# Turned outputs in PSUM, eight slots of masked outputs, and three reorderings in an AdaLN block with expert attention

**Trace summary.** How to read it: one execution, slowest core, us unless ns; L and a number is a source line. 1 busy time by engine, 2 the same in 40 slices (tenths; PEclk the granted TensorE clock), 3 DMA queues, 4 the chain that set the end, 5 groups by cost and what they waited for, 6 DMA issues and landing times.

```text
span 963.4 us, 19327 instructions
## 1 busy us (share of the span) xinstructions
PE 925.1 (96%) x8056; PEld 679.9 (71%) x8056; DVE 702.7 (73%) x1467; ACT 400.1 (42%) x515; POOL 239.8 (25%) x351
## 2 busy tenths in 40 slices
PE   6499999999999999999999999999999999999997
PEld 5377788875567778885547878887555777888643
DVE  5679777757778877756787887766667887774763
ACT  3252477532043357743015337764202434774100
POOL 3610444310101244430010234441001123443000
PEclk9699999999999999999999999999999999999999
DMA  9490000020319000030038400003020900002000
GB/s 262 128 2 1 1 3 2 21 70 1 110 22 2 1 2 3 3 89 1 1 110 24 1 1 2 3 2 89 1 87 19 6 1 1 3 2 68 23 1 22
DMA packets 51225, 28.69 MB, mean 30 GB/s; under 512 B 35137, under 2 KB 47810, under 8 KB 50498
## 3 DMA queue, kind: packets, MB, share of 16 engines
q1 hardware_dynamic: 50994, 27.06, 24.3%
q10 hardware_dynamic: 144, 0.39, 0.2%
HBM read 22.99 MB, written 4.33 MB: 28 GB/s over the span
## 4 chain that ended last, share of the span: by engine, by line
PE 89%; DVE 4%; issue 2%; ACT 2%; POOL 1%; DMA 0%; SPq 0%; DVEq 0%; ACTq 0%; POOLq 0%
PE PS L1218 23%; PE PS L1120 15%; PE PS L1139 15%; PE PS L1087 8%; PE PS L1158 5%; PE PS L1160 5%; PE PS L1159 5%; PE PS L1060 5%; PE PS L964 4%; DVE v_sb L811 3%; ACT p_sb L606 1%; PE PS L981 1%; POOL v_lo L407 1%; PE PS L996 1%; PE PS L1006 1%
## 5 line engine op out<-in xcount | busy, mean ns | idle before, releaser
L786 DVE CUSTOM_DVE_ANT_0 PS<-PS,causal_row 128x640 f32<-128x640 f32 (+7 forms) x256 | 192.4, 774 | 81.8 <-PE PS L1087 81.4
L1218 PE MATMUL PS<-qk,o_w 128*128 128x512 f32 x512 | 226.8, 594 | 0.2 <-DVE o_sb L831 0.2
L606 ACT ACTIVATE p_sb<-PS 128x768 f32<-128x768 f32 (+7 forms) x256 | 155.7, 649 | 158.2 <-PE PS L1120 157.7
L1218 PEld LDWEIGHTS PS<-qk,o_w 128*128 128x128 f32 x512 | 94.5, 190 | 107.1 <-issue 103.3
L811 DVE COPY_PREDICATED v_sb<-p_sb,PS 128x512 f32<-128x512 uint32 x224 | 152.9, 739 | 18.2 <-PE PS L1160 15.4
L1139 PE MATMUL PS<-v_sb,p_sb 128*64 128x65 f32 x4608 | 156.6, 224 | 0.0
L1139 PEld LDWEIGHTS PS<-v_sb,p_sb 128*64 128x64 f32 x4608 | 142.7, 138 | 18.4 <-issue 11.9
L427 POOL TENSOR_SCALAR_AFFINE_SELECT p_sb<-p_sb 128x128 f32<-128x128 f32 x256 | 91.4, 368 | 202.5 <-ACT p_sb L606 200.6
L1120 PE MATMUL PS<-q_hl,k_hh 128*128 128x512 f32 (+3 forms) x384 | 119.0, 364 | 6.9 <-ACT p_sb L606 3.6
L874 DVE SCALAR_TENSOR_TENSOR qk<-k_hh,qk 128x1024 f32<-128x1024 f32 x96 | 113.7, 1221 | 12.7 <-PE PS L1218 7.4
L1087 PE MATMUL PS<-k_hh,q_hl 128*128 128x512 f32 (+3 forms) x384 | 105.9, 360 | 3.3 <-issue 3.3
(11 more groups left out here) (140 smaller groups left out, 968.1 us busy)
## 6 DMA issues: line engine op xcount, KB each, us to landing
k_hh<-sel_rows SPq DMA_DIRECT2D x24, 256.0 KB, 5.1
v_lo<-v_lower SPq DMA_DIRECT2D x3, 2048.0 KB, 8.0
x_sb<-x SPq DMA_DIRECT2D x4, 512.0 KB, 4.9
qk<-v_exp SPq DMA_DIRECT2D x1, 2048.0 KB, 9.4
o_w<-o_exp SPq DMA_DIRECT2D x4, 512.0 KB, 13.5
v_lower<-v_lo SPq DMA_DIRECT2D x1, 2048.0 KB, 6.3
q_hl<-sel_rows SPq DMA_DIRECT2D x8, 256.0 KB, 3.9
out<-v_sb SPq DMA_DIRECT2D x4, 512.0 KB, 3.3
```

The costliest lines, as they stand in the source:

```text
L606: nc.scalar.activation(p_sb[:, h % 2, P_AT[j]:P_AT[j + 1]], src, ACT.Exp, scale=SCALE).then_inc(prob_ready, 1)
L786: v.tensor_tensor_reduce(keys_of, keys_of, causal_row[:, N - 128 * (t + 1):N], 1.0, -3e38, ALU.add, ALU.max, m8[:, h % 2, t:t + 1]).then_i ...
L1218: last = mm(bank(i), o_w[:, n, :], z[:, n % Z_SLOTS, i * 512:(i + 1) * 512], start=n == 0, stop=n == HP * E - 1)
```

**Starting point.**

| what | value |
|---|---|
| median of 3 runs | 964.51 us (963.97 to 965.35) |
| profiled execution, its own time | 965.14 us |
| its span | 963.4 us |
| TensorE busy | 925.1 us (96%) |
| VectorE busy | 702.7 us (73%) |
| ScalarE busy | 400.1 us (42%) |
| GpSimd busy | 239.8 us (25%) |
| chain that ended last, TensorE's share | 89% |
| TensorE idle ahead of maxima, nothing named | 3.3 us, 4 times, 0.8 at most |
| TensorE idle ahead of scores, nothing named | 1.9 us, 4 times, 0.5 at most |
| VectorE idle for a slot of masked outputs | 7.4 us, 15 times |
| VectorE idle for a copied pair of turned outputs | 4.8 us, 2 times |

**Task.**

```python
h = _layernorm(x) * (1 + cb) + sb
q = (h @ w_q) ; k = (h @ w_k)                       # 8 heads of 64
gates = sigmoid(h @ w_gate)                          # 8 experts a head
sel = argmax(gates) ; gm = one_hot(sel) * gates
values = einsum('bhne,ehdk,bnd->bhnk', gm, value_experts, h)
attn = softmax(causal(q * SCALE @ k.T))
out = attn @ values
out = einsum('bhne,ehkd,bhnk->bhnd', gm, output_experts, out).sum(heads)
x = x + gb * out
```

**Modification.**

- Turned outputs of pair p stand in PSUM banks 2 and 3 (p even) or 4 and 5 (p odd). VectorE reads them there, and ScalarE no longer copies them. The second pair is turned right behind the first, ahead of the outputs of head 7; the third and fourth are turned behind products 8 and 16 (before, the second to fourth stood behind products 2, 10 and 18).
- The SBUF place of the copies becomes two more slots of masked outputs (8, not 6).
- In head 7's pass, four tiles of head 6's outputs stand ahead of the first scores, not three, and the later ones move up by one.
- The rows of chosen experts are loaded only when row 7 has landed.
- The first maximum of head 0 stands behind product 10 of the values (before: 8), the second behind 13 (before: 12).

```diff
--- before.py
+++ after.py
@@ -42,8 +42,8 @@
 )
 SECOND_ORDER = HEAD_ORDER
 LAST_ORDER = (
-    ("values", (0, 1, 2)), ("score", (0, 1)), ("values", (3,)), ("score", (2, 3)), ("values", (4,)), ("score", (4, 5)),
-    ("values", (5,)), ("score", (6, 7)), ("values", (6, 7)),
+    ("values", (0, 1, 2, 3)), ("score", (0, 1)), ("values", (4,)), ("score", (2, 3)), ("values", (5,)), ("score", (4, 5)),
+    ("values", (6,)), ("score", (6, 7)), ("values", (7,)),
 )
 FIRST_ORDER = (
     ("max", (4,)), ("score", (0, 1)), ("max", (5,)), ("score", (2,)), ("max", (6,)), ("score", (3,)), ("max", (7,)),
@@ -55,13 +55,13 @@
 PICKS = [sum(e > 0 for _, e in VALUE_ORDER[:n]) for n in range(T * E + 1)]
 
 PROJECTED = {2: 2, 5: 3, 15: 4, 26: 5, 37: 6, 46: 7}
-VALUES_MAX = {8: 0, 12: 1, 16: 2, 20: 3, 24: 4, 28: 5, 32: 6, 37: 7}
+VALUES_MAX = {10: 0, 13: 1, 16: 2, 20: 3, 24: 4, 28: 5, 32: 6, 37: 7}
 VALUES_ROW = 43
 VALUES_MAX_2 = {47: 0, 49: 1, 53: 2, 57: 3}
 
 P_AT = [128 * (T * j - j * (j - 1) // 2) for j in range(T + 1)]
 
-Z_SLOTS = 6
+Z_SLOTS = 8
 
 
 def adaln_block(nc, x, w_qk_t, b_q, b_k, lepe_w, lepe_b, w_q, w_k, w_gate, v_exp, o_exp, c_t, w_mod, consts, out):
@@ -185,7 +185,6 @@
         sel_ready = sem("sel_ready", 1)
         sel_stored = sem("sel_stored", 16 * H)
         oT_ps = sem("oT_ps", HP)
-        oT_ready = sem("oT_ready", HP)
         selB_in = [sem(f"selB_in_{p}", 32) for p in range(HP)]
         z_ready = sem("z_ready", HP * E)
         z_used = sem("z_used", HP * E)
@@ -263,7 +262,7 @@
         q_hm, k_l1 = sb("q_hm", [128, 2, N], f32r), sb("k_l1", [128, 2, N], f32r)
 
         spread_all = qk[:, :, :, :].rearrange("p a h n -> p (a h) n")
-        z, oT = spread_all[:, 0:Z_SLOTS], spread_all[:, Z_SLOTS:8]
+        z = spread_all[:, 0:Z_SLOTS]
         wmod_sb, sign_sb = spread_all[:, 7, 0:6 * C], spread_all[:, 6, 0:2 * B].rearrange("p (m b) -> p m b", b=B)
         v_once = spread_all[:, 2:6].rearrange("p h n -> p (h n)").rearrange("p (e n) -> p e n", e=E)
         w_once = spread_all[:, 1, N - H * K:N], spread_all[:, 6, B * C:B * C + H * K]
@@ -302,6 +301,9 @@
         def chosen(p):
 
             return q_hl[:, 2, :] if p == 0 else k_hh[:, (p + 1) % 3, :]
+
+        def turned(p):
+            return bank(2 + 2 * (p % 2), 2)
 
         def value_slot(n):
             return bank((n + 1) % 4)
@@ -370,6 +372,7 @@
                     sp.dma_start(q_hm[other(h).start:other(h).start + 1, h % 2, :].bitcast(f32),
                                  mrow[:, h % 2, :].bitcast(f32)).then_inc(maxrow_in, 16)
                 sp.wait_ge(sel_stored, upto(sel_stored, 16 * H))
+                sp.wait_ge(maxrow_in, upto(maxrow_in, 16 * H))
                 sp.wait_ge(score_ps, upto(score_ps, T * (H - 2)))
                 spread_experts(0)
                 spread_experts(1)
@@ -535,13 +538,6 @@
             def gate_exp():
                 act.wait_ge(top_ready, upto(top_ready, 1))
                 nc.scalar.activation(gate[:], top[:], ACT.Exp, scale=-1.0).then_inc(topexp_ready, 1)
-
-            def copied(p):
-
-                act.wait_ge(oT_ps, upto(oT_ps, p + 1))
-                if p >= 2:
-                    act.wait_ge(z_ready, upto(z_ready, E * (p - 1)))
-                nc.scalar.activation(oT[:, p % 2, :], bank(2, 2), ACT.Copy).then_inc(oT_ready, 1)
 
             def batch(last):
                 def upper_parts(h, step):
@@ -608,14 +604,14 @@
                         if n == 3 and 3 <= h + 2 < H:
                             upper_parts(h + 2, 2)
 
-                for what in (copied, 0), modulated, h_natural, exp_keys, (copied, 1), exp_queries, (copied, 2), \
-                        (copied, 3), modulated_2:
-                    if isinstance(what, tuple):
-                        what[0](what[1])
-                    elif not last:
-                        upto.ahead = 1
-                        what()
-                        upto.ahead = 0
+                if not last:
+                    upto.ahead = 1
+                    modulated()
+                    h_natural()
+                    exp_keys()
+                    exp_queries()
+                    modulated_2()
+                    upto.ahead = 0
                 act.wait_ge(z_used, upto(z_used, HP * E))
                 act.wait_ge(gb_ready, upto(gb_ready, 1))
                 nc.scalar.activation(yT, bank(0, 2), ACT.Copy, scale=gb_sb[:]).then_inc(yT_ready, 1)
@@ -867,11 +863,11 @@
                 for n in range(HP * E):
                     p, e = divmod(n, E)
                     if e == 0:
-                        dve.wait_ge(oT_ready, upto(oT_ready, p + 1))
+                        dve.wait_ge(oT_ps, upto(oT_ps, p + 1))
                         dve.wait_ge(selB_in[p], upto(selB_in[p], 32))
                     if n >= Z_SLOTS:
                         dve.wait_ge(z_used, upto(z_used, n - Z_SLOTS + 1))
-                    v.scalar_tensor_tensor(z[:, n % Z_SLOTS, :], chosen(p).bitcast(f32), float(e), oT[:, p % 2, :],
+                    v.scalar_tensor_tensor(z[:, n % Z_SLOTS, :], chosen(p).bitcast(f32), float(e), turned(p),
                                            ALU.is_equal, ALU.mult).then_inc(z_ready, 1)
                     if n == 2:
                         heads_out(H - 1, 1)
@@ -1190,13 +1186,15 @@
 
                 def turn_pair(p):
 
-                    if p:
-                        pe.wait_ge(oT_ready, upto(oT_ready, p))
+                    if p >= 2:
+                        pe.wait_ge(z_ready, upto(z_ready, E * (p - 1)))
                     pe.wait_ge(o_ready, upto(o_ready, 4 * (p + 1)))
-                    transpose_tiles(2, lambda t: o_sb[:, t, 2 * p:2 * p + 2, :].rearrange("p h k -> p (h k)"), oT_ps)
+                    transpose_tiles(2 + 2 * (p % 2), lambda t: o_sb[:, t, 2 * p:2 * p + 2, :].rearrange("p h k -> p (h k)"),
+                                    oT_ps)
 
                 pe.wait_ge(prob_ready, upto(prob_ready, T * H))
                 turn_pair(0)
+                turn_pair(1)
                 for n in range(4):
                     av_tile(H - 1, n)
                 if not last_batch:
@@ -1218,7 +1216,7 @@
                         last = mm(bank(i), o_w[:, n, :], z[:, n % Z_SLOTS, i * 512:(i + 1) * 512],
                                   start=n == 0, stop=n == HP * E - 1)
                     last.then_inc(z_used, 1)
-                    if e == 2 and p + 1 < HP:
+                    if n in (E, 2 * E):
                         turn_pair(p + 1)
                     if n == 0:
                         pe.wait_ge(o_ready, upto(o_ready, 2 * H))
```

**After the run.** Change in run time: -0.32%.

The changed kernel takes 961.79 us, median of 7 runs (961.19 to 962.67), against 964.73 us for the kernel before on the same chip (7 runs, 963.97 to 965.96). The ratio is 0.9968, 95% interval 0.9958 to 0.9978: 2.9 us less. The profiled execution of the changed kernel has a span of 960.7 us, 2.7 us under that of before.

What follows compares the result with a forecast made beforehand. TensorE, busy for 96% of the span, was taken to bound the kernel. Four batches times (0.6 us for the maxima + 0.5 us for head 7) made 4.4 us, from 964.5 to 960.1 us, range 958.2 to 962.8.

Steps and rivals of the forecast that it cites:

- two waits in each of four batches: TensorE's waits ahead of head 0's first maximum (0.81 us) and in head 7 (0.58 and 0.57 us idle) get filled.
- The maxima: Head 0's first maximum: two products of about 0.70 us fill TensorE's 0.81 us wait; gain 0.6 us a batch, not 0.8.
- Head 7: Start of head 7: a fourth tile, about 0.7 us, ahead of the first score covers TensorE's idle time; gain 0.5 us a batch.
- the step that failed: Head 7's new order: the fourth tile covers the 0.47 us wait for row 7's load, longer tiles precede the next scores.
- The early second turn: Second turn moved ahead of head 7's last outputs: the same work earlier, no gain counted.
- The way to a slower kernel: Values: VectorE stays behind after the moved maximum, TensorE waits 1.1 us more a batch; near 968 us, chance of slower 0.03.
- the copies which leave ScalarE and the two more slots: Masked products: four copies of about 1.0 us leave ScalarE, two slots come; no gain, TensorE busy for all 70.40 us.
- VectorE loses nothing by reading PSUM: VectorE's same form reads PSUM in 1224 ns against 1221 ns from SBUF, so nothing is lost.
- The later loads of experts: Loads of the rows of experts, started later, have some 9 us in hand; no gain or loss counted.

**Why the kernel became faster, and where the prediction missed.**

The main cause is that two waits of TensorE, the engine that bounds the kernel, were filled with work that it had to do anyway. One is the wait ahead of head 0's first maximum, 0.8 us a batch: with those two maxima moved alone the kernel took 963.14 us instead of 964.91 us, ratio 0.9985. The other stands in the pass of head 7, 0.5 us a batch ahead of its first scores, and filling it needs two parts of this change together: the new order of outputs and scores, and the second pair turned early. With the new order and the early turn alone, and with ScalarE's copies, six slots, old maxima and old loads, it took 963.07 us instead of 964.69 us, ratio 0.9987. The two ratios make 2.7 us and the two differences of medians 3.4 us, for 2.9 us measured for the whole change; each part is known to about 0.9 us.

That TensorE bounds the kernel and that the gain comes from two waits in each of four batches was right. The prediction had 960.1 us, a gain of 4.4 us; the time was 961.79 us, a gain of 2.9 us. By the two traces 1.67 us came from the values (1.39 us in the last three batches), for 2.4 us forecast, and 1.32 us from head 7, for 2.0 us.

The maxima were given 0.6 us a batch: 0.8 us of wait, less a new wait for VectorE, which reads the moved maximum later. The new wait is there, 0.30 us in each batch, in the place that was named, and the gain is 0.42 to 0.50 us in the last three batches, in the trace of the maxima alone 0.19 to 0.37 us. The mechanism held and the size was too large, which the prediction's own figures show: a reading that ends near 295.5 us, for a bank asked for near 295.1 us, costs 0.4 us, and 0.8 less 0.4 is 0.4 us, not 0.6.

Head 7 was given 0.5 us a batch, because a fourth tile of outputs ahead of the first scores would cover the wait for row 7's load. It measured 0.29 to 0.35 us. Two things were left out. One bears on the size: the fourth tile itself waits for GpSimd's mask of head 6, so that of 0.48 us of idle time 0.13 us came back. The order as such is worth 0.28 us, as the last batch shows, which has no next one to prepare (19.01 us for 19.29 with the order alone); where the remaining 0.07 us went is not shown.

The other is the step that failed: it looked only at that wait. With the new order alone the wait for row 7 went as foreseen, but the kernel became slower, 966.20 us against 964.91 us, ratio 1.0015 (1.0006 to 1.0024). Work put ahead of the last scores delays what hangs on them: exponential, mask, GpSimd's inverse deviation of the next batch, VectorE's normalised tiles; and TensorE, with less work left, then waited inside its turning of those tiles, 2.03 us for 1.22. That this wait was the loss is shown: with the deviation computed ahead of head 7's masks instead, the same order took 963.19 us against 964.69 us, ratio 0.9982, and the turning 1.02 us.

The early second turn was called the same work earlier, with no effect. That was wrong too. It is 0.87 us of work in just the place where TensorE would otherwise wait: with it added to the new order the turning of the normalised tiles took 1.16 us, not 2.03. In this change the order pays only because of it, so that head 7 gained at all was luck as far as the prediction goes. With the turned outputs, the early turn and the slots, but the old order, head 7 of the second batch, less the moved turn, took 18.41 us for 18.60, as the turning of the tiles took 1.02 us and not 1.22; with the whole change it took 18.25 us. The time of that kernel with the old order can't be told from no change (ratio 0.9994, 0.9985 to 1.0003).

The way to a slower kernel that the prediction named did not come: the values became shorter in every batch, and TensorE's wait for VectorE's picks behind the values is 1.0 us in all both before and after. Its price was also rounded down, as four times 1.1 us from 964.5 us is 968.9 us, not 968.

That the copies which leave ScalarE and the two more slots bring nothing was right as far as the runs can tell: the kernel with both, the early turn and the old order had the ratio 0.9994. TensorE was busy in all of the 70.4 us of the masked products before, and is after; ScalarE, which loses 16 copies of 1.0 us, was busy for 42% of the span. That VectorE loses nothing by reading PSUM was right: 1216 ns for the masking form, 1221 ns from SBUF. The Trainium skill, "VectorE: DVE Perf Modes", section "Walkthrough: the 8-slice pipeline in each mode", says of its Mode 1× that it takes fp32 and PSUM operands alike, at one result a cycle. The trace agrees in that the two durations are the same within 5 ns.

The later loads of experts changed nothing to the good: with them alone the kernel took 965.38 us against 964.91 us, ratio 1.0008 (0.9999 to 1.0017), and the wait for row 7 stayed at 0.5 us a batch.

**What to carry to other kernels.**

When you fill a wait by moving work ahead of something, list what hangs on that something on the other engines and where the bounding engine meets it again; the wait you fill may reappear there, larger. Work that depends on nothing near, here one more turn, belongs between the last producer and that meeting point, and a small step of the next stage (here 1.64 us of GpSimd) belongs ahead of the current stage's last work if its inputs are ready. Try the parts of a change alone and in pairs: the new order of head 7 cost 1.3 us by itself and paid only with the early turn, or with the early deviation. And compare the duration of the same instructions before and after: the wait that cost this was counted as busy time of TensorE (2.03 us for 1.22), and the list of waits hardly showed it (12.4 us for 12.3).

**What the runs showed of the hardware.**

A load of 4 KB from SBUF to SBUF took 1.81 us from its issue to the next load, which waited for it, and loads of 256 KB queued behind it did not make it later (1.85 us from its issue to the scores that need it with them, 1.84 us without). An inverse deviation of only 8 numbers a partition took GpSimd 1.64 us, three times its two masks of 128 columns together (0.54 us), so on this engine a small operation can be the long link of a chain.
